# Second layer of a two-layer transformer: one PSUM bank a batch that gathers x3, attended values and result

**Trace summary.** How to read it: one execution, slowest core, us unless ns; L and a number is a source line. 1 busy time by engine, 2 the same in 40 slices (tenths; PEclk the granted TensorE clock), 3 DMA queues, 4 the chain that set the end, 5 groups by cost and what they waited for, 6 DMA issues and landing times. The chain is left out here.

```text
span 992.7 us, 22054 instructions
## 1 busy us (share of the span) xinstructions
PE 936.6 (94%) x7133; PEld 798.3 (80%) x7133; DVE 530.1 (53%) x1300; ACT 517.7 (52%) x1310; POOL 494.8 (50%) x659
## 2 busy tenths in 40 slices
PE   6999999999989969999999999999999999898885
PEld 4777777777758949999999999999999998676653
DVE  2788898888873622462232323223232323899972
ACT  3787877777764613333333333433333343588774
POOL 2444345665654166755444453444444442577773
PEclk9999999999999979999999999999999999999999
DMA  5234454544533454433322222122222227433301
GB/s 170 80 124 148 136 174 128 118 154 134 156 112 113 130 107 76 51 48 48 57 40 46 39 39 32 29 42 33 44 33 38 38 40 192 126 96 97 96 33 43
DMA packets 86128, 85.39 MB, mean 86 GB/s; under 512 B 19297, under 2 KB 81185, under 8 KB 85889
## 3 DMA queue, kind: packets, MB, share of 16 engines
q1 hardware_dynamic: 70336, 65.28, 22.1%
q0 software_dynamic: 15680, 18.69, 12.5%
HBM read 52.54 MB, written 31.39 MB: 85 GB/s over the span
## 5 line engine op out<-in xcount | busy, mean ns | idle before, releaser
L1751 ACT ACTIVATE b_hiddenT<-b_H,b_b 128x128 f32<-128x128 f32 x568 | 161.8, 368 | 333.3 <-PE b_H L1581 290.2
L1581 PEld LDWEIGHTS b_H<-b_rowsT,b_w 128*128 128x128 f32 x2272 | 265.9, 192 | 9.5 <-issue 4.9
L1581 PE MATMUL b_H<-b_rowsT,b_w 128*128 128x128 f32 x2272 | 267.5, 276 | 4.2 <-issue 3.6
L1602 PE MATMUL b_Y<-w_sb,b_hiddenT 128*128 x1136 | 260.2, 382 | 5.0 <-issue 4.9
L1602 PEld LDWEIGHTS b_Y<-w_sb,b_hiddenT 128*128 128x128 f32 x1136 | 212.2, 192 | 33.3 <-issue 7.1
L1519 POOL DMA_INDIRECT ffn_rows<-b_y,b_slots x71 | 139.8, 1969 | 196.4 <-DVE b_y L1686 115.4
L1682 DVE TENSOR_TENSOR b_y<-b_Y,b_b 128x256 f32<-128x256 f32 x71 | 30.2, 425 | 312.1 <-PE b_Y L1602 266.0
L1669 DVE COPY b_w<-w_sb 128x2048 f32 x71 | 87.7, 1235 | 35.8 <-issue 32.0
L1508 POOL DMA_INDIRECT b_rows<-xn_rows,b_slots x71 | 74.7, 1052 | 60.2 <-PE b_xT L1570 41.1
L1243 ACT COPY a_probsT<-a_T 120x512 f32<-120x512 f32 x128 | 74.7, 584 | 48.7 <-PE a_T L939 39.6
L423 POOL DMA_INDIRECT buckets<-r_pay,r_place x64 | 69.7, 1089 | 44.6 <-DVE r_pay L373 20.4
(11 more groups left out here) (232 smaller groups left out, 1293.5 us busy)
## 6 DMA issues: line engine op xcount, KB each, us to landing
w_sb<-in_L_ffn_W SPq DMA_DIRECT2D x32, 512.0 KB
x_rows<-a_x SPq DMA_DIRECT2D x32, 128.0 KB
xn_rows<-a_xn SPq DMA_DIRECT2D x32, 128.0 KB
shared_rows<-a_shared SPq DMA_DIRECT2D x32, 128.0 KB
b_spare<-shared_rows SPq DMA_DIRECT2D x16, 256.0 KB
ffn_rows<-b_spare SPq DMA_DIRECT2D x16, 256.0 KB
c_x<-x_rows SPq DMA_DIRECT2D x16, 256.0 KB, 3.0
c_acc<-ffn_rows SPq DMA_DIRECT2D x16, 256.0 KB, 2.8
```

The source lines that it names most:

```text
L1581: j = pe.matmul(H_ps[i][:, c * P:(c + 1) * P], w1c[i][:, k * HID + c * P:k * HID + (c + 1) * P], xT[:, k * P:(k + 1) * P], start=(k == 0), ...
L1602: j = pe.matmul(y_ps[i][:, 0:D], hT[i][:, c * P:(c + 1) * P], w2_sb[:, bass.ds(e * (HB * D) + c * D, D)], start=(c == 0), stop=(c == HB - 1))
L1751: j = act.activation(hT[i][:, c * P:(c + 1) * P], H_ps[i][:, c * P:(c + 1) * P], ACT.Gelu, bias=b1c[i][:, c:c + 1])
```

**Timings so far.**

- median of 3 runs: 996.68 us (995.83 to 997.13)
- the profiled execution, its own time: 994.44 us
- its span (first to last instruction): 992.7 us
- busy over the span: TensorE, VectorE, ScalarE, GpSimd: 936.6, 530.1, 517.7, 494.8 us
- row statistics of the first `acc` in the second layer (VectorE): 842.68 us from the span's start
- first scores, their mask on VectorE: 853.26, 854.43 us
- mask of the last batch's scores: 970.25 us
- ScalarE copy of one transposed context (128x240), mean: 355 ns
- time from issue to landing of a 256 KB load of `acc`: 2.8 us

**Task.**

```python
q  = LN(x) @ L0_Wq;  k, v = split(ctx_1024 @ L0_Wkv)              # 16 heads of 16
x  = x + softmax(q k^T / 4) v
f  = LN(x)
w  = top2(softmax(f @ gate_W)), scaled to sum 1                   # 8 experts
h  = 0.5*gelu(f @ shared_W + shared_b) + sum_e w_e*(gelu(f @ W1[e] + b1[e]) @ W2[e] + b2[e])
x3 = x + LN(h)*gamma + beta
# second layer: the stage that the change touches
Z  = (LN(x3) @ Wq) (ctx @ Wk)^T / 16;  Z = -1e9 where mask == 0   # per batch 256 x 120
x4 = x3 + softmax(Z) (ctx @ Wv)
# blocks of 32 values of LN(x4): scale = max|.| / 7.5, rounded to the 6-bit e2m3 grid
out = x4 + dequantised(LN(x4)) @ dequantised(weight)^T + bias
```

**Change tried.** x3 goes into one of three PSUM banks `f_ps` as soon as it is there; the attended values are added in the same bank, with the division by the sum of exponentials done ahead of that: ScalarE writes a diagonal matrix of the inverse sums and the probabilities are turned by a product with it, where they were transposed with the identity. Statistics and normalisation of x4 read the bank, and bias (a product of a row of ones and the bias row) and result are added to it. x4 in SBUF, its combination on VectorE and the copy of the bias on ScalarE are gone. To free two banks, context transposes and keys share one, so that the next context is transposed after the values of this one. Ten contexts are made before the cycles instead of seven. Partition `p` now holds rows 2p and 2p+1 of a batch, so that loads and stores of x2, `acc`, mask and result move 2 KB pieces (mask 960 B) instead of pieces of one row. The lists of steps of all engines are reordered, with a pipeline two cycles longer.

```diff
-        x4, xn4 = ring("c_x4_", T2, n=2), ring("c_xn4_", T2, n=2)
+        xn4, dg = ring("c_xn4_", T2, n=2), ring("c_diagonal", [P, 2, P], n=2)
...
+        ones = sb("c_ones", [P, P])
...
-        g_bank = ps("c_g_ps", [P, 512])
-        g_ps = g_bank[:, 0:KC * CTX].rearrange("p (k c) -> p k c", k=KC)
+        g_ps = ctxT_bank[:, 256:256 + KC * CTX].rearrange("p (k c) -> p k c", k=KC)
...
-        o_ps = ps("c_o_ps", T2)
         xdT_ps = ps("c_xdT_ps", [P, 2, KC, P])
-        f_ps = ps("c_f_ps", T2)
+        f_ps = [ps(f"c_f_ps{i}", T2) for i in range(RING)]
...
-        CYCLES = range(-3, B + 3)
-        EARLY = 7
+        CYCLES = range(-4, B + 4)
+        EARLY = 10
...
-                return a[b * S:(b + 1) * S, :].rearrange("(u p) d -> p u d", p=P)
+                return a[b * S:(b + 1) * S, :].rearrange("(p u) d -> p (u d)", p=P)
...
-                sp.dma_start(acc[i][:], rows(acc_d, n)).then_inc(s_acc_in[i], 16)
+                sp.dma_start(flat(acc[i]), rows(acc_d, n)).then_inc(s_acc_in[i], 16)
...
-            sp.dma_start(bound[:].bitcast(I32).rearrange("p b u c -> p (b u) c"),
-                         mask.rearrange("b (u p) c -> p (b u) c", p=P)).then_inc(s_mk, 16)
-            for n in range(RING):
-                load_x2(n)
+            sp.dma_start(bound[:].bitcast(I32).rearrange("p b u c -> p b (u c)"),
+                         mask.rearrange("b (p u) c -> p b (u c)", p=P)).then_inc(s_mk, 16)
+            for n in range(CTX_RING, CTX_RING + 4):
+                load_context(n)
             for s, value in past["added"]:
                 sp.wait_ge(s, value)
             for n in range(RING):
                 load_acc(n)
-            for n in range(CTX_RING, B):
+                load_x2(n)
+            for n in range(CTX_RING + 4, B):
                 load_context(n)
-            for c in CYCLES:
+            for c in range(-5, B + 4):
                 if exists(c - 2):
                     sp.wait_ge(s_o, c - 1)
-                    sp.dma_start(rows(out, c - 2), o[c % 2][:]).then_inc(s_ost[c % 2], 16)
-                if exists(c + 5) and c + 5 >= RING:
-                    load_acc(c + 5)
+                    sp.dma_start(rows(out, c - 2), flat(o[c % 2])).then_inc(s_ost[c % 2], 16)
+                if RING <= c + 5 < B:
                     load_x2(c + 5)
+                if RING <= c + 8 < B:
+                    load_acc(c + 8)
...
             for c in CYCLES:
-                scale_back(c - 2)
-                inverse_std(N4, c - 1, s_xn4)
-                inverse_std(N3, c + 1, s_xn3)
+                inverse_std(NA, c + 3, s_x3)
+                inverse_std(N3, c + 2, s_xn3)
                 to_blocks(c - 1)
-                inverse_std(NA, c + 3, s_x3)
+                inverse_std(N4, c, s_xn4)
+                scale_back(c - 1)
...
+                ge(dve, s_o_p, n - 2)
...
-                dve.wait_ge(s_x4, n + 1)
-                stats(N4, x4[n % 2], n)
...
-            def attended(n):
-                if not exists(n):
-                    return
-                i = n % 2
+            def inverse_sums(n):
+                if not exists(n):
+                    return
                 dve.wait_ge(s_e, n + 1)
-                dve.reciprocal(rs[i][:], psum_[i][:]).then_inc(s_rs, 1)
-                dve.wait_ge(s_rs, n + 1)
-                dve.wait_ge(s_o_p, n + 1)
-                ge(dve, s_f_p, n - 1)
-                ge(dve, s_xn4, n - 1)
-                for u in range(2):
-                    j = dve.scalar_tensor_tensor(out=x4[i][:, u, :], in0=o_ps[:, u, :],
-                                                 scalar=rs[i][:, u:u + 1], in1=x3[n % RING][:, u, :],
-                                                 op0=ALU.mult, op1=ALU.add)
-                j.then_inc(s_x4, 1)
+                ge(dve, s_dg, n - 1)
+                dve.reciprocal(rs[n % 2][:], psum_[n % 2][:]).then_inc(s_rs, 1)
...
             for c in CYCLES:
                 bounded(c)
-                stats_acc(c + 3)
                 residual(c + 2)
+                inverse_sums(c)
+                stats_x3(c + 2)
+                centre(c + 3)
                 scales(c - 1)
-                stats_x3(c + 2)
-                attended(c)
+                stats_acc(c + 4)
                 stats_x4(c)
-                centre(c + 3)
...
+            def diagonals(n):
+                if not exists(n):
+                    return
+                act.wait_ge(s_rs, n + 1)
+                ge(act, s_pT_p, n - 1)
+                for u in range(2):
+                    j = act.activation(dg[n % 2][:, u, :], ident[:], ACT.Identity,
+                                       scale=rs[n % 2][:, u:u + 1])
+                j.then_inc(s_dg, 1)
...
-            def lay_bias(n):
-                if not exists(n):
-                    return
-                if n == 0:
-                    act.wait_ge(second["s_vec"], 32)
-                    act.wait_ge(s_fb, 1)
-                ge(act, s_o, n)
-                act.copy(f_ps[:], fb[:].unsqueeze(1).broadcast_to(T2)).then_inc(s_fb, 1)
+                act.copy(o[n % 2][:], f_ps[n % RING][:]).then_inc(s_o, 1)
             load_exp_and_log(nc, act)
             keep_context(0)
             for n in range(EARLY):
-                keep_context(n + 1)
                 keep_keys(n)
                 keep_values(n)
+                keep_context(n + 1)
             for c in CYCLES:
-                n = c + EARLY
-                exps(c)
-                normalise_x4(c - 1)
-                if late(n + 2):
-                    keep_keys(n + 2)
-                keep_probsT(c)
+                exps(c - 1)
+                normalise_x4(c - 2)
+                diagonals(c - 1)
+                keep_result(c - 4)
+                keep_probsT(c - 1)
+                keep_xdT(c - 3)
+                keep_xnT(c)
                 normalise_x3(c + 1)
-                keep_result(c - 2)
-                lay_bias(c - 1)
-                if late(n + 3) and n + 3 > EARLY:
-                    keep_context(n + 3)
-                round_blocks(c - 1)
-                keep_xnT(c + 1)
-                if late(n + 1):
-                    keep_values(n + 1)
-                keep_xdT(c - 1)
+                round_blocks(c - 2)
+                n = c + 11
+                if late(n):
+                    keep_keys(n)
+                    keep_values(n)
+                    if n + 1 < B:
+                        keep_context(n + 1)
         def tensor(pe):
             def turn_quantised(n):
@@ -2279,26 +2278,31 @@
             def start_result(n):
                 if not exists(n):
                     return
-                pe.wait_ge(s_x4, n + 1)
-                pe.wait_ge(s_fb, n + 2)
-                pe.matmul(f_ps[:].rearrange("p u d -> p (u d)"), ident[:],
-                          x4[n % 2][:].rearrange("p u d -> p (u d)"),
-                          start=False, stop=False, skip_group_check=True)
+                pe.wait_ge(s_x3, n + 1)
+                ge(pe, s_o, n - 2)
+                pe.matmul(f_ps[n % RING][:].rearrange("p u d -> p (u d)"), ident[:],
+                          x3[n % RING][:].rearrange("p u d -> p (u d)"),
+                          start=True, stop=False, skip_group_check=True)
             def linear(n):
                 if not exists(n):
                     return
+                if n == 0:
+                    pe.wait_ge(second["s_vec"], 32)
+                    pe.wait_ge(s_tie, 2)
                 pe.wait_ge(s_xdT, n + 1)
                 for u in range(2):
+                    pe.matmul(f_ps[n % RING][:, u, :], ones[0:1, :], fb[0:1, :],
+                              start=False, stop=False, skip_group_check=True)
                     for k in range(KC):
-                        j = pe.matmul(f_ps[:, u, :], xdT[n % 2][:, u, k, :], wdT[:, k, :],
+                        j = pe.matmul(f_ps[n % RING][:, u, :], xdT[n % 2][:, u, k, :], wdT[:, k, :],
                                       start=False, stop=(k == KC - 1), skip_group_check=True)
                 j.then_inc(s_f_p, 1)
             def turn_context(n):
                 pe.wait_ge(s_ctx_in[n % CTX_RING], 16 * (n // CTX_RING) + 16)
-                ge(pe, s_ctxT, n)
+                ge(pe, s_g, n)
                 for k in range(KC):
                     j = pe.transpose(ctxT_ps[:, k, :],
                                      ctx_t[n % CTX_RING][0:CTX, k * P:(k + 1) * P],
@@ -2318,7 +2322,6 @@
             def keys(n):
                 pe.wait_ge(s_ctxT, n + 1)
-                ge(pe, s_g, n)
                 for m in range(KC):
                     for k in range(KC):
                         j = pe.matmul(g_ps[:, m, :], wkq[:, k, m * P:(m + 1) * P],
@@ -2349,10 +2352,11 @@
             def turn_probs(n):
                 if not exists(n):
                     return
-                pe.wait_ge(s_e, n + 1)
+                pe.wait_ge(s_dg, n + 1)
                 ge(pe, s_pT, n)
                 for u in range(2):
```

(76 more changed lines are left out.)

**Predicted.** The prediction took VectorE to set the last stage's pace, TensorE close behind. +10 ahead of the first scores, +6 late, -2 later made +14, rounded down to +13: 1009.5 us, range 1000 to 1019.

**Outcome.** Run time went up by 2.6%.

The changed kernel took 1021.67 us (median of 10 runs, 1017.98 to 1026.02) against 995.67 (10 runs, 990.28 to 1000.93): a ratio of 1.0258, 95% interval 1.023 to 1.0287. It is slower by some 26 us, where the prediction had 13 and a range that ended at 1019.

What follows compares the result with a forecast made beforehand.

Steps and rivals of the forecast that it cites:

- Late cycles: Last stage, five intervals with late contexts: from 7.7 to 8.9 us each as TensorE gets more work, +6 us.
- TensorE's added work: Last stage: bias product and two more passes for scaled transposes, together about 1.1 us a batch on TensorE.
- Ahead of the first scores: Before the first scores: key products wait for ScalarE's copies, plus a tenth context and a copy; 853.3 to about 863, +10.
- the 2 + 2 forecast: Ahead of first scores: +2 us for ten instead of nine contexts, +2 for another context's copies preceding that of xnT.
- Later cycles: Last stage, the ten intervals without late contexts: held by a loop put at 7.5 us, -2 us.
- a chain through scores, exp, diagonal and copies: Ten later intervals: this loop, through the transpose to the next scores, was to set the pace at 7.5 us.
- TensorE's work at 6.9 us a batch: Last stage: what TensorE would need for a batch after the change, 8.9 us with a late context.
- what set the old pace of 7.7 us: Last stage before the change: VectorE, busy 18.7 of 20 us, was said to set it, TensorE close behind.
- Cost of the bias product: TensorE, last stage: a product of one row, four passes of 256 columns at 0.25 us each, per batch.
- Transfers in pieces of two rows: Loads and stores moving two rows at once: claimed to be off the path that sets the time.
- The drain: End of the kernel, after the last batches' cycles: claimed to stay near 22 us.

**Why the prediction was right on the direction and too small on the size.**

The kernel became 26 us slower (1021.67 against 995.67), mainly because of the order of ScalarE's list in the cycles that still make contexts (the late cycles; they are the five intervals between VectorE's masks of the scores of batches 0 and 5). There the copies of a late context's keys, values and next transpose stand ahead of the batch's exps. The last of them waits for TensorE's last step for that context, so exps and diagonals come only when TensorE has run out of work. With those copies moved behind the diagonals and nothing else changed, the five intervals took 40.7 us instead of 55.3 (38.3 before), and the second layer 170.0 instead of 185.4. The second cause is the bank that context transposes and keys now share, 7.0 us ahead of the first scores.

- **Late cycles, forecast +6, measured +17.0.** This is the step that failed. The forecast added TensorE's new passes and a context's work to the interval (7.7 to 8.9 us) and took it that TensorE would stay busy. It read the lists of the two engines one at a time. Put side by side, they close a loop: scores, late products, their copies, exps, diagonals, transposed probabilities, next scores. TensorE waited 11.2 us for diagonals in five cycles, and the granted clock went from 1.00 to between 0.57 and 0.92 in seven slices of 4 us, each a mean of the full rate (2.4 GHz) and the lower level (1.2 GHz). With useless products in those waits the clock stayed at full rate and the stretch took 48.6 us: 6.6 of the excess are passes at the lower level and 7.9 the waiting. By the Trainium skill, "TensorE: Matmul & The Clock Gate", Part 1, the array's default is the throttled state and activity lifts it; the filled waits agree. What the forecast had priced, TensorE's added work, cost +2.4 us and not +6: that is what was left of the excess once ScalarE's copies were moved. It had charged the bias product to all five intervals, and only the last two contain one; these two took 9.7 and 9.5 us, more than its 8.9, and the first three 6.6 to 7.7. Nor do the waits alone settle where the clock falls: with ScalarE's order as in the changed kernel and only the bias products left out, the stretch took 48.7 us, 6.5 less, of which 3.1 are the bias products of two batches and the rest passes that now ran at full rate behind waits as long as before.
- **Ahead of the first scores, forecast +10, measured +11.2.** Here the mechanism and the size were right. With one bank for the context's transpose and its keys, the next transpose must follow ScalarE's copy of these keys, and the next keys wait for the next copy: 2.74 us a context instead of 1.97. With the early keys in a bank of their own and the old order, 7.0 of the 11.2 us went. The remaining 4.2 fit the 2 + 2 forecast for the tenth context and for the first batch's copy behind a late context's. With both repairs in, the first row transposes start 22.3 us after the first context transpose, where it was 20.35 before, and the first scores 3.7 us after these, where it was 1.4; what lies in either was not tried alone. The Trainium skill, "PSUM — Partial Sum Buffer", section "PSUM bank collisions raise a hardware error", asks that a bank be guarded by semaphore whatever the addresses in it. The kernel keeps to that, and the guard's price here is the 0.77 us a context; no run left it out.
- **Later cycles (the ten intervals after the late ones), forecast -2, measured -4.6.** The sign was right and the reason wrong. I had a chain through scores, exp, diagonal and copies at 7.5 us. In fact TensorE was busy 20.00 of 20 us at 7.29 us a batch. Without the bias product a batch took 6.98, with TensorE idle part of the time. The forecast put TensorE's work at 6.9 us a batch, which was too low by its own numbers: 15.60 of 20 us at 7.7 us a batch are 6.0, and four passes at 0.25 with 0.2 for the transposes are 1.2, not 1.1; that makes 7.2. It also took VectorE for what set the old pace of 7.7 us all along. In this stretch VectorE was busy only 17.76 of 20 us before, and TensorE waited for the exps in every batch, up to 1.4 us; what set the old pace here, and so which of the removed pieces of work brought the gain, was not tried alone.
- **Cost of the bias product, forecast 1.0 us a batch (four passes at 0.25), measured 1.55** (the linear step takes 3.28 us with it and 1.73 without). A pass with one row of weights kept TensorE busy 0.35 us, not 0.25, and the result's passes between got longer as well. The Trainium skill, "TensorE: Matmul & The Clock Gate", section "Why this matters for your kernels", says that a single product over few rows takes the time of a full one; the trace shows that it is not cheaper, and here it was dearer.
- **Transfers in pieces of two rows, forecast off the path.** No run tried them alone. The median landing of a load of `acc` is 3.1 us after and 2.8 before, and of x2 3.5 and 3.0, so no gain in latency shows; the stretch before the first scores is explained without them.
- **The drain, forecast unchanged, measured +0.6**, no more than it varied between traces of the same work (22.4 and 23.0 in two of the kernel before).

The stretches of the second layer explain 24.2 us of the difference, where the forecast had 14: the late cycles are 11.0 over it, the start 1.2, and the later cycles took 2.6 of the error back by luck, for the wrong reason. The rest lies ahead of it, where the start of the layer moved by 9.5 us between two traces of one and the same kernel; whether some part of it belongs to the change stays open.

With both causes repaired the kernel took 1.0045 times the time before (1.0011 to 1.0079). So the idea, VectorE's work moved to a bank on TensorE, about breaks even in this form: 4.6 us gained in the later cycles, 2.4 paid in the late ones and 4.2 ahead of the first scores. Whether more can be had from it was not tried: in three late cycles TensorE still waited 4.1 us in all, for copies of keys that stand right behind the diagonals.

**What to carry to other kernels.**

When a change moves steps within in-order lists, follow one loop across all engines through each kind of cycle, also the few that carry extra work: a copy that waits for an engine's last product must not stand ahead of what that engine needs next. Work taken off the busiest engine is worth at most the distance to the second, and here that one received more than the first gave up (0.88 us off VectorE, at least 1.5 onto TensorE). Compare stretches between events that both traces have; they repeat within a few tenths of a us where the whole time spreads by ten.

**What the runs showed of the hardware that I had not expected.**

- In the changed kernel TensorE waited 1.7 to 2.8 us for diagonals every 9 to 14 us, and behind four of the five waits its clock stood at the lower level for parts of the following us (granted 0.57 to 0.71 in slices of 4 us). Waits of the same length did not always do it: the first one, 2.20 us, was followed by passes at full rate, and after 2.32 and 2.27 us the clock fell in the changed kernel and stayed at 1.00 without the bias products. With ScalarE's copies moved, TensorE waited 1.6 us twice and the clock stayed at 1.00. What decides between the two isn't shown.
- The clock's price was nearly as large as that of the waits that let it fall (6.6 and 7.9 us), and 1.3 us of useless products in each wait bought it back.
- A product over one row costs more than one over 128 rows when it alternates with them: 0.31 us (0.63 for two) from start to start for each of its passes, and 0.265 for the result's passes after it, 0.216 when these run alone.
